# Experts' bias rows made one stage earlier, GpSimd's addition in four parts, 21 loads in GpSimd's queue, a new order

## What was changed

A set `GPSIMD_LOADS` names 21 loads, the 16 of the feed-forward weights and the five of `O0`, `K1`, `V1`, `Q1`, `O1`, that are issued in GpSimd's queue and counted by semaphores of their own. GpSimd adds the bias `b2` to the residual in four steps of one tile, `b2.0` to `b2.3`, where it was one step over all four. Two `scalar_tensor_tensor` operations on 128 x 1 columns become `tensor_scalar`. All six listings are in a new order; of that the diff below shows the places where the loads, the bias rows, the values' projection `V.0.3.1` and the first steps of each listing stand.

```diff
@@ -63,6 +63,7 @@
 NORMED = ((1, 0), (1, 3))
+GPSIMD_LOADS = tuple(f"{kind}{n}" for kind in "at" for n in range(8)) + ("O0", "K1", "V1", "Q1", "O1")
@@ -91,56 +92,57 @@
 LAYER0_MAXIMA = """
-    const opening ctx.1 V.0.0.0 load.c1 V.0.1.0 w.K0 V.0.2.0 V.0.3.0 s.norm0.0 s.norm0.1 load.K0 s.norm0.2 load.x0
-    n.norm0.0 n.norm0.1 load.c2 s.norm0.3 n.norm0.2 load.Q0 load.a2 V.0.3.1 V.0.2.1 ctx.2 n.norm0.3 V.0.0.1 K.0.1.1
-    load.a1 w.Q0 V.0.1.1 maskin X.0.0 K.0.0.2 X.0.1 load.a0 X.0.2 X.0.3 K.0.0.0 Q.0.0 Q.0.1 K.0.1.2 K.0.0.1
-    M.0.0.0.0 load.a4 M.0.0.3.1 M.0.0.0.1 abs.0 abs.1 K.0.1.0 M.0.1.3.1 M.0.0.3.0 K.0.2.2 abs.2 M.0.1.3.0 load.a3
...
+    const opening ctx.1 s.norm0.0 s.norm0.1 V.0.0.0 s.norm0.2 load.c1 n.norm0.0 load.x0 V.0.1.0 load.K0 load.c2
+    n.norm0.1 s.norm0.3 w.K0 n.norm0.2 load.Q0 V.0.2.0 load.a0 load.a1 n.norm0.3 V.0.3.0 V.0.2.1 ctx.2 V.0.0.1 X.0.0
+    load.a2 X.0.1 K.0.1.1 X.0.2 X.0.3 K.0.0.2 w.Q0 V.0.1.1 K.0.0.0 abs.0 Q.0.0 Q.0.1 K.0.1.2 K.0.0.1 M.0.0.3.0
+    load.a3 abs.1 M.0.0.2.1 K.0.2.2 M.0.0.0.1 Q.0.2 M.0.1.2.1 M.0.1.3.1 M.0.0.0.0 K.0.1.0 M.0.0.3.1 M.0.0.2.0
...
+    V.0.1.2 abs.7 M.0.2.2.1 M.0.3.3.1 M.0.2.0.1 V.0.0.2 M.0.3.0.1 M.0.3.1.1 maskin M.0.3.1.0 w.O0 V.0.2.2 load.t0
 """
 LAYER0_ATTENTION = """
-    S.0.0.0 means bo.0 tern.0 load.t0 S.0.0.1 load.t1 load.t2 W.0.0.0 S.0.0.2 maskrow W.0.0.1 tern.1 S.0.0.3 load.t3
-    rows.0.2 W.0.0.2 S.0.1.0 tern.2 W.0.0.3 N.0.0 load.t4 S.0.1.1 W.0.1.0 S.0.1.2 load.x1 W.0.1.1 tern.3 S.0.1.3
-    load.t5 W.0.1.2 rows.0.3 S.0.2.0 tern.4 W.0.1.3 N.0.1 S.0.2.1 load.t6 W.0.2.0 S.0.2.2 W.0.2.1 S.0.2.3 tern.5
-    W.0.2.2 S.0.3.0 W.0.2.3 S.0.3.1 N.0.2 W.0.3.0 tern.6 S.0.3.2 W.0.3.1 tern.7 N.0.3.0 load.t7 N.0.3.1 S.0.3.3
...
+    S.0.0.0 means bo.0 tern.0 bias.0 load.t1 S.0.0.1 W.0.0.0 load.t2 S.0.0.2 rows.0.2 tern.1 W.0.0.1 S.0.0.3 load.t3
+    W.0.0.2 S.0.1.0 W.0.0.3 maskrow load.t4 tern.2 S.0.1.1 load.x1 N.0.0 W.0.1.0 load.t5 S.0.1.2 tern.3 W.0.1.1
+    S.0.1.3 W.0.1.2 rows.0.3 S.0.2.0 tern.4 W.0.1.3 S.0.2.1 W.0.2.0 S.0.2.2 N.0.1 tern.5 W.0.2.1 S.0.2.3 load.t6
+    W.0.2.2 N.0.2 load.t7 S.0.3.0 W.0.2.3 tern.6 S.0.3.1 W.0.3.0 load.K1 S.0.3.2 tern.7 late.0 W.0.3.1 S.0.3.3
+    W.0.3.2 N.0.3.0 W.0.3.3 N.0.3.1 N.0.3.2 w.K1 P.0.0 P.0.1 O.0.0 s.norm2.0 N.0.3.3 n.norm2.0 O.0.1 O.0.2 C.0.0
...
 """
 LAYER0_NET = """
-    U.0.1 R.0.2 K.1.1.0 Z.0.0 b2 K.1.2.1 A.0.1 U.0.2 Z.0.1 load.V1 R.0.3 mask K.1.3.2 bias.1 K.1.0.1 G.0.0 load.Q1
...
+    U.0.1 load.V1 R.0.2 bias.1 Z.0.0 K.1.1.0 C.0.3 A.0.1 K.1.2.1 b2.2 U.0.2 Z.0.1 R.0.3 load.Q1 K.1.0.1 G.0.0 b2.3
+    A.0.2 U.0.3 Z.0.2 G.0.1 s.norm1.0 A.0.3 K.1.1.1 Z.0.3 G.0.2 s.norm1.1 s.norm1.2 n.norm1.0 n.norm1.1 w.V1
...
 """
 LAYER1_ATTENTION = """
-    S.1.1.0 rows.1.1 W.1.0.3 rows.1.2 S.1.1.1 rows.1.3 W.1.1.0 split.g1 load.g0 N.1.0 S.1.1.2 W.1.1.1 S.1.1.3
-    split.u1 W.1.1.2 load.u0 S.1.2.0 load.u2 W.1.1.3 load.d0 S.1.2.1 W.1.2.0 split.g0 S.1.2.2 W.1.2.1 S.1.2.3 N.1.1
-    W.1.2.2 split.u0 S.1.3.0 N.1.2 W.1.2.3 N.1.3.0 N.1.3.1 S.1.3.1 W.1.3.0 S.1.3.2 W.1.3.1 S.1.3.3 W.1.3.2 W.1.3.3
+    S.1.1.0 W.1.0.3 rows.1.2 N.1.0 S.1.1.1 W.1.1.0 split.g1 S.1.1.2 L.1.3 W.1.1.1 S.1.1.3 load.g0 W.1.1.2 load.u0
+    split.u1 rows.1.3 S.1.2.0 W.1.1.3 N.1.1 S.1.2.1 split.g0 W.1.2.0 S.1.2.2 W.1.2.1 S.1.2.3 split.u0 W.1.2.2
+    S.1.3.0 N.1.2 N.1.3.0 W.1.2.3 S.1.3.1 W.1.3.0 S.1.3.2 N.1.3.1 load.u2 W.1.3.1 S.1.3.3 W.1.3.2 gbias load.d0
+    N.1.3.2 W.1.3.3
 """
 EXPERTS = """
-    P.1.0 gbias load.d1 O.1.0 load.g2 P.1.1 s.normE.0 N.1.3.2 N.1.3.3 n.normE.0 split.d0 O.1.1 exlo split.u2 O.1.2
-    inputs split.d1 O.1.3 Gg.0 split.g2 exbias gate.0 split.g4 up.0 glu.0 load.d2 mix.0 Gg.1 gate.1 split.d2 Gu.0
...
+    P.1.0 O.1.0 P.1.1 s.normE.0 N.1.3.3 n.normE.0 load.d1 split.d0 load.g4 O.1.1 exlo load.g2 O.1.2 inputs split.u2
+    split.d1 O.1.3 Gg.0 Gu.0 gate.0 load.u3 Gg.1 split.g4 up.0 Gu.1 exbias mix.0 split.g2 load.d2 up.1 gate.1
...
 """
@@ -318,10 +320,12 @@
 
 
     load_landed = {s: sem(f"landed_{s}") for s in raw_slots}
+    fetched = {s: sem(f"fetched_{s}") for s in ("p0", "p1", "r0", "r1")}
     load_value = {}
     for name in every_load:
         earlier = [x for x in every_load[:every_load.index(name) + 1] if x not in ("c0", "V0")]
-        load_value[name] = 16 * sum(slot_of[x] == slot_of[name] for x in earlier)
+        load_value[name] = 16 * sum(slot_of[x] == slot_of[name] and (x in GPSIMD_LOADS) == (name in GPSIMD_LOADS)
+                                    for x in earlier)
     xz_landed, xres_landed, small_landed, rows_made = sem("xz_landed"), sem("xres_landed"), sem("small_landed"), sem("rows_made")
     late_landed, mask_landed, moe_landed, out_landed = sem("late_landed"), sem("mask_landed"), sem("moe_landed"), sem("out_landed")
     bo_landed, b2_landed, mask_in_landed = sem("bo_landed"), sem("b2_landed"), sem("mask_in_landed")
@@ -393,7 +397,7 @@
         eng.wait_ge(counter.sem, counter.at[event])
 
     def landed(eng, name):
-        eng.wait_ge(load_landed[slot_of[name]], load_value[name])
+        eng.wait_ge((fetched if name in GPSIMD_LOADS else load_landed)[slot_of[name]], load_value[name])
 
     def last_of(kind, layer):
         return [st for st in STEPS if st[0] == kind and st[1] == layer][-1]
@@ -502,7 +506,7 @@
                     sp.dma_start(xz, x_view).then_inc(xz_landed, 16)
                 elif st == ("load", "x1"):
                     sp.dma_start(xres[:, :, :], x_view).then_inc(xres_landed, 16)
-                elif st[0] == "load":
+                elif st[0] == "load" and st[1] not in GPSIMD_LOADS:
                     load(st[1])
                     if st[1] == "K0":
                         sp.dma_start(qkv_bias[:, :, :, :], a["qkv_b"]).then_inc(small_landed, 16)
@@ -522,7 +526,7 @@
                 elif st[0] == "maskin":
                     sp.dma_start(mask_u8[:, :], a["mask"]).then_inc(mask_in_landed, 16)
                 elif st == ("bias", 1):
-                    sp.wait_ge(b2_added, 1)
+                    sp.wait_ge(b2_added, NT)
                     sp.dma_start(idx_i[:, :], a["idx"]).then_inc(moe_landed, 16)
                     sp.dma_start(rw[:, :], a["rw"]).then_inc(moe_landed, 16)
                     sp.dma_start(db, a["db"]).then_inc(moe_landed, 16)
@@ -1245,7 +1249,7 @@
                 nc.vector.tensor_scalar(zback[:, col], zclip[:, col], 1.0 / 127.0, wmean[:, 0:1], ALU.mult, ALU.mult)\
                     .then_inc(zscale_made, 1)
                 dve.wait_ge(zscale_made, 4 * t + 4)
-                nc.vector.scalar_tensor_tensor(zmul[:, col], zrec[:, col], 127.0, rms[:, col], ALU.mult, ALU.mult)\
+                nc.vector.tensor_scalar(zmul[:, col], zrec[:, col], 127.0, rms[:, col], ALU.mult, ALU.mult)\
                     .then_inc(zmul_made, 1)
 
             def quantise_input(t):
@@ -1287,7 +1291,7 @@
                 nc.vector.tensor_scalar(gback[:, col], gclip[:, col], 1.0 / 127.0, wmean[:, 1:2], ALU.mult, ALU.mult)\
                     .then_inc(gscale_made, 1)
                 dve.wait_ge(gscale_made, 3 * t + 3)
-                nc.vector.scalar_tensor_tensor(gmul[:, col], grec[:, col], 127.0, grms[:, col], ALU.mult, ALU.mult)\
+                nc.vector.tensor_scalar(gmul[:, col], grec[:, col], 127.0, grms[:, col], ALU.mult, ALU.mult)\
                     .then_inc(gmul_made, 1)
                 dve.wait_ge(gmul_made, t + 1)
                 dve.wait_ge(gsum_made, t + 1)
@@ -1299,7 +1303,7 @@
                 nc.vector.tensor_scalar(gq, g_act[:, t % 2, :], ROUND + 127.0, -ROUND, ALU.min, ALU.add).then_inc(gq_made, 1)
 
             def net_residual(t):
-                dve.wait_ge(b2_added, 1)
+                dve.wait_ge(b2_added, t + 1)
                 dve.wait_ge(f2_done, t + 1)
                 nc.vector.scalar_tensor_tensor(xres[:, t, :], bank[ring_bank(f"D{t}")], gback[:, t:t + 1], xres[:, t, :],
                                                ALU.mult, ALU.add).then_inc(x2_made, 1)
@@ -1481,13 +1485,11 @@
                 pool.wait_ge(rms_step, 3 * t + 3)
                 nc.gpsimd.tensor_tensor(rms[:, col], rms[:, col], half[:, col], ALU.pow).then_inc(rms_made, 1)
 
-            def net_bias():
+            def net_bias(t):
                 pool.wait_ge(b2_landed, 16)
-                for t in range(NT):
-                    after(pool, z_made, ("norm2", t))
-                nc.gpsimd.tensor_tensor(xres[:, :, :], xres[:, :, :], b2_rows[:, :].unsqueeze(1).to_broadcast([P, NT, D]),
-                                        ALU.add).then_inc(b2_added, 1)
-                pool.wait_ge(b2_added, 1)
+                after(pool, z_made, ("norm2", t))
+                nc.gpsimd.tensor_tensor(xres[:, t, :], xres[:, t, :], b2_rows[:, :], ALU.add).then_inc(b2_added, 1)
+                pool.wait_ge(b2_added, t + 1)
 
             def hidden_norm(t):
 
@@ -1547,8 +1549,12 @@
                     after(pool, x_done, ("X", 1, KC - 1))
                     nc.gpsimd.memset(q_stack[96:97, :, :].bitcast(F32), MASKED_PAIR).then_inc(rows_made, 1)
```

(63 more changed lines are left out.)

## What the kernel has to compute

```
x = x + cross_attention(layernorm(x), ctx, W_Q, W_K, W_V, W_O, biases)            # 16 heads of 32, softmax over 512 keys
h = gelu(bitlinear(layernorm(x), w1, b1));  x = x + bitlinear(h, w2, b2)          # 512 -> 2048 -> 512
    # bitlinear(x, w, b): x is rmsnormed and rounded to 8 bits by row,
    # w is rounded to -1, 0, 1 after division by mean(|w|) of the whole matrix
x = x + cross_attention(layernorm(x), ctx, Wq, Wk, Wv, Wo, biases, key mask)
x = x + experts(layernorm(x))   # 8 experts, 2 named by router_indices for each position:
    # gate, up = x @ gate_up_proj[e] + gate_up_proj_bias[e]; gate = min(gate, 7); up = clip(up, -7, 7)
    # y += weight * (((up + 1) * gate * sigmoid(1.702 * gate)) @ down_proj[e] + down_proj_bias[e])
```

## Baseline

| | us |
|---|---|
| median of 3 runs | 437.47 |
| lowest, highest | 432.75, 476.15 |
| profiled execution, its own time | 435.15 |
| its span, slowest core (core 1) | 433.6 |
| spans of the 8 cores | 424.9 to 433.6 |
| granted clock, core 1 and the lowest and highest | 0.987; 0.987 to 1.000 |
| busy: TensorE, VectorE, ScalarE, GpSimd | 403.6, 337.3, 260.9, 54.8 |

### Profiler output for the unedited kernel

How to read it: one execution, slowest core, us unless ns; L and a number is a source line. 1 busy time by engine, 2 the same in 40 slices (tenths; PEclk the granted TensorE clock), 3 DMA queues, 4 the chain that set the end, 5 groups by cost and what they waited for, 6 DMA issues and landing times.

```text
span 433.6 us, 7236 instructions; the slowest of 8 cores (424.9 to 433.6 us)
## 1 busy us (share of the span) xinstructions
PE 403.6 (93%) x2833; PEld 192.7 (44%) x2833; DVE 337.3 (78%) x408; ACT 260.9 (60%) x309; POOL 54.8 (13%) x100
## 2 busy tenths in 40 slices
PE   2999999898999899999989998899999979999996
PEld 0445444344556434444445443335655423444443
DVE  2486499787797989989999668966059589988974
ACT  4464443349998921267684574548999484855730
POOL 9351000000000004323016300002000000000000
PEclk9999999998999999999999999969999999999999
DMA  7987989986477360634623561000043859795740
GB/s 215 296 266 187 245 188 230 231 254 234 150 240 223 99 192 27 121 97 141 138 94 118 165 152 40 0 0 4 5 152 142 223 191 343 244 308 206 275 153 24
DMA packets 44611, 71.66 MB, mean 165 GB/s; under 512 B 4169, under 2 KB 16458, under 8 KB 44450
## 3 DMA queue, kind: packets, MB, share of 16 engines
q1 hardware_dynamic: 44002, 70.15, 55.8%
q10 hardware_dynamic: 576, 1.05, 0.9%
HBM read 57.44 MB, written 1.05 MB: 135 GB/s over the span
## 4 chain that ended last, share of the span: by engine, by line
PE 72%; DVE 11%; ACT 6%; DMA 5%; issue 4%; POOL 1%; SPq 0%; DVEq 0%; ACTq 0%
PE banks L559 10%; PE banks L560 10%; PE banks L561 10%; PE banks L675 6%; PE banks L851 4%; ACT probs L1037 4%; PE banks L700 3%; PE banks L728 3%; PE banks L852 3%; PE banks L853 3%; DVE maxima L1169 3%; PE banks L795 3%; DMA w_hi<-in_gub 2%; PE banks L733 2%; DMA raw<-in_ctxT 2%
## 5 line engine op out<-in xcount | busy, mean ns | idle before, releaser
L1169 DVE TENSOR_REDUCE maxima<-banks 128x2 f32<-128x1024 f32 x64 | 74.6, 1217 | 9.4 <-PE banks L675 9.3
L1037 ACT ACTIVATE probs<-banks 128x1024 f32<-128x1024 f32 x64 | 61.9, 1025 | 4.3 <-PE banks L700 3.8
L989 ACT ACTIVATE stage<-banks,qkv_bias 128x512 f16<-128x512 f32 x32 | 22.0, 687 | 62.3 <-PE banks L561 59.4
L675 PE MATMUL banks<-k_stack,q_stack 97*128 97x512 f16 x128 | 34.2, 390 | 7.0 <-DVE maxima L1169 3.8
L728 PE MATMUL banks<-probs,v 128*32 128x128 f32 (+1 forms) x768 | 35.3, 318 | 2.6 <-ACT probs L1037 2.6
L700 PEld LDWEIGHTS banks<-q_stack,k_stack 99*128 99x128 f16 x384 | 25.5, 99 | 26.3 <-ACT probs L1037 17.9
L1410 DVE SCALAR_TENSOR_TENSOR stage<-banks,qkv_bias,stage 128x512 f16<-128x512 f32 x32 | 23.8, 746 | 16.9 <-ACT stage L989 16.9
L700 PE MATMUL banks<-q_stack,k_stack 99*128 99x128 f16 (+1 forms) x384 | 35.8, 240 | 1.1 <-ACT probs L1037 0.6
L559 PE MATMUL banks<-ctx_hl,w_hi 128*128 128x512 f16 x96 | 36.4, 379 | 0.0
L561 PE MATMUL banks<-ctx_hl,w_lo 128*128 128x512 f16 x96 | 36.4, 379 | 0.0
L560 PE MATMUL banks<-ctx_hl,w_hi 128*128 128x512 f16 x96 | 36.4, 379 | 0.0
(11 more groups left out here) (223 smaller groups left out, 820.7 us busy)
## 6 DMA issues: line engine op xcount, KB each, us to landing
k_stack<-stage SPq DMA_DIRECT2D x72, 128.0 KB, 3.5
raw<-in_gu SPq DMA_DIRECT2D x9, 1024.0 KB, 5.8
v<-in_gu SPq DMA_DIRECT2D x7, 1024.0 KB, 7.4
raw<-in_w1T SPq DMA_DIRECT2D x6, 1024.0 KB, 5.5
raw<-in_w2T SPq DMA_DIRECT2D x6, 1024.0 KB, 6.8
raw<-in_w SPq DMA_DIRECT2D x5, 1024.0 KB, 5.3
v<-in_dw SPq DMA_DIRECT2D x5, 1024.0 KB, 10.2
q_stack<-stage SPq DMA_DIRECT2D x24, 128.0 KB, 4.0
```

Of the source, the lines that this page charges most:

```text
L675: mm = nc.tensor.matmul(pairs[MAX_PAIR[st]][:, i, :], q_stack[0:ROWS_MAX, h, P * t:P * t + P], k_stack[0:ROWS_MAX, h, S * c:S * c + S], st ...
L989: nc.scalar.activation(stage[:, j % STAGES, 0, :], bank[pair_bank(st)], ACT.Identity, bias=bias)\
L1037: nc.scalar.activation(probs[:, i_st % 2, 2 * j:2 * j + 2, :], pairs[j][:, :, :], ACT.Exp, scale=SCALE).then_inc(exp_done.sem, 1)
L1169: nc.vector.tensor_reduce(maxima[:, g, 2 * j:2 * j + 2, t:t + 1].rearrange("p h o -> p (h o)"), pairs[MAX_PAIR[st]][:, :, :], AX, ALU.max) ...
```

## Expected

The prediction took TensorE to bound the kernel, busy for 403.6 of 433.6 us. It summed 435.15 - 2.5 - 1.5 - 1 + 1 to about 431 us and predicted 431.3 us, within 426.5 to 437.5.

## Timing with the edit

The edit cost 3.8% of the run time.

| | before | changed |
|---|---|---|
| median of all runs, us | 454.4 (4 runs) | 450.9 (4 runs) |
| lowest and highest, us | 432.75, 476.15 | 448.9, 452.96 |
| ratio, 95% interval | | 1.038, 1.032 to 1.044: slower |
| span of the profiled core, us | 433.6 (core 1) | 451.1 (core 6) |
| TensorE busy, idle, us | 403.6, 30.0 | 412.5, 38.6 |

The account below looks back on a forecast made before the run.

Parts of the forecast that it names:

- TensorE bounds this kernel, so a change of order can only win back gaps.: Whole kernel: TensorE is busy 403.6 of 433.6 us; three gaps of 4.3, 2.1 and 3.0 us lie where the change acts.
- the clock as a risk: Early stretch: part of the gain may be lost, as the slowest core's granted clock is already 0.987; no size given.
- 1 us of new gaps: GpSimd's queue: its descriptors and transfers meeting others, where DMA engines are already 92% busy, cost 1 us.
- About 2.5 us: End of second attention, 349 to 358 us: bias rows fetched and made earlier leave the chain, saving 2.5 of 3.0 us.
- 1.5 us: From 45 to 105 us: V.0.3.1 behind the first maxima lets VectorE begin them some 5 us earlier, saving 1.5 us.
- 1 us of the 2.1: From 140 to 155 us: the last rounded block's load, issued earlier outside SyncE's queue, saves 1 of 2.1 us.
- The strongest way to the other side: GpSimd issues late, 16 feed-forward blocks each arrive some 0.8 us late: about 446 us; slower by over 2% given 0.11.

## Review

### Why the prediction was wrong

The prediction said 431.3 us, slightly faster; the kernel took 450.9, slower by 3.8% (3.2 to 4.4%). The main cause is the move of the loads to GpSimd's queue. With the new order alone and all loads in SyncE's queue the median span of the cores of a die was 428.3 us, as in the kernel before (428.4 us on the same chip), and in the changed kernel 443.7 us; with the old order and 20 of the 21 loads in GpSimd's queue the ratio to the kernel before was 1.037 (1.024 to 1.050).

**"TensorE bounds this kernel, so a change of order can only win back gaps."** That holds for winning: 30.0 us of idle time were there, much of it at the start and the end. It left out losing. The change added 8.6 us of idle time on the slowest core, and there the gaps cost about twice their length, since the granted clock was 0.82 to 0.93 in the stretches that have most of them: TensorE's busy time for the same matmuls rose from 403.6 to 412.5 us (by the medians of the eight cores from 400.8 to 406.6). The prediction did name the clock as a risk, without a size.

**"1 us of new gaps" for the queue.** This is the step that failed: the price of issuing the loads from GpSimd, which no row showed, was put at 1 us, as if the queue were free but for some contention. Measured by landmarks against the new order alone, the queue costs 13.3 us, in three parts:

- 5.4 us before the first block is rounded (110.8 against 105.4 us). The loads of the first readings of the feed-forward weights start one by one, and the last is read at 98.9 in place of 94.6 us. Meanwhile the loads meet the 128 KB copies that stack K and Q. In the new order with SyncE's queue these copies hold ScalarE up by 0.0 us (median of the eight cores, 25 to 110 us), in the changed kernel by 4.8 us, and the first maximum is 2.6 us later. TensorE's own wait for them rises from 0.8 to 2.3 us. In the old order ScalarE waited 3.4 us for them with SyncE's queue and 4.3 us with GpSimd's, TensorE 0.3 and 6.5 us: the copies are waited for longer with the loads in GpSimd's queue in either order.
- 2.2 us in the rounding stage (46.2 against 44.0 us), because a load starts only when the one before it has landed. The cause is the length of GpSimd's descriptor ring: with 1536 in place of 1024 bytes GpSimd's waits by "issue", for nothing that the profile shows, fell from 100.1 to 4.1 us, and the stage took 43.6 us. How much of the ring one load fills no run shows; by the packet counts of the two pages a load is 272 packets in GpSimd's queue, 17 for each of 16 DMA engines, and 528 in SyncE's, 33 for each. The time did not follow (median core span 442.1 against 443.7 us): the earlier loads met the copies of K and Q, for which ScalarE then waited 10.2 us in place of 4.8, and the first maximum came 3.2 us later.
- 5.7 us from the second attention's inputs to the experts' (114.9 against 109.2 us). GpSimd must first make the last inverse standard deviation, then issue `O1`, which lands 9.0 us later; ScalarE, whose list has the splitting of `O1` ahead of the next projections, waits 5.9 us. With this one load back in SyncE's queue the stretch took 109.3 us. It is the load's place in the new order together with the queue: in the old order, with `O1` in GpSimd's queue as well, the stretch took 110.8 us, before 110.0.

That these parts add up is by landmarks of single executions, on two chips. With the rounded blocks and `K1` back in SyncE's queue the ratio was still 1.035, so the first part and the last stand without the second. The cause of the first part stays open: whether it is more the late first readings or more the slower copies was not separated, and with the longer ring the last reading came later still, at 101.2 us.

**"About 2.5 us" for the bias rows.** They were to be made before the last divisions, so that TensorE no longer waits behind their transfer. The wait was really on the path of the core that was read, but it was not worth this much: moving that step alone in the kernel before changed the median from 442.56 to 442.42 us, and the median core span from 430.7 to 429.8 us. The wait of 4.1 us and the gap of 3.0 us were those of one core in one execution; five of the eight cores had no gap there. A page is that of the slowest core, so it shows just the gaps that made it the slowest. Closing this one could have saved at most 2.9 us in that execution, where the next core's span was 430.7 us beside 433.6, and nothing in an execution without it.

**"1.5 us" for the projection V.0.3.1 behind the first maxima.** VectorE was to begin on the maxima some 5 us earlier. With the new order alone the first maximum came at 51.0 us in place of 52.2, 1.2 us earlier, not 5, and the first rounding at 105.4 in place of 106.0: 0.6 of the 1.5 us that were counted, by single executions.

**"1 us of the 2.1" for the last rounded block's load, "in a queue that SyncE's waits don't hold".** Not there. With the loads in SyncE's queue the last rounding began at 149.4 us, before at 148.6; with GpSimd's at 157.0. The loads were freed of SyncE's waits and got GpSimd's: each stood behind the landing of the one before.

**"The strongest way to the other side", 446 us.** This rival, that GpSimd issues late behind its own waits or while VectorE holds it up, had the direction right, and "slower by over 2%" was given 0.11. GpSimd's own waits are what made `O1` late; for the feed-forward blocks it was the wait for the load before to land, which the rival does not name. It priced these sixteen at 0.8 us each and left out `O1` and the clock. That VectorE holds GpSimd up is neither shown nor ruled out: from GpSimd's record of a load to its first packet it takes 1.5 to 4.7 us on core 6, and no run separates what the longer ones wait for.

The Trainium skill, "DMA: Bandwidth & Descriptors", section "Issuing engines are not separate DMA queues", says that all queues run on the same 16 DMA engines and that issuing from several saves only the sequencer's time. The traces agree that nothing is gained beyond that, and add a loss: with 20 loads moved to GpSimd's queue in the old order the kernel took 1.037 times as long. The same page of the Trainium skill, section "Anatomy of one DMA — SWDGE (gpsimd) path", gives 2.0 us and a byte term, from which 1 MiB is an estimate of 4.4 us; on the changed kernel's slowest core the 21 loads took 5.4 to 9.6 us to land, median 7.7, beside other traffic, and the measurement decides. The section "SWDGE vs HWDGE vs iDMA" of that page of the Trainium skill has GpSimd writing its descriptors into rings in SBUF, which is the ring whose length the run with 1536 bytes changed.

### What to carry to other kernels

A load moved to GpSimd's queue gets that engine's in-order waits, the room of a ring that may hold a single large load, and its transfers are no longer placed between the small copies of another queue; before moving one, list what stands ahead of it there and ask whether two fit. Where one in-order list already places the large loads between small copies that others wait for, that queue may be doing useful work: here it kept ScalarE's wait for the copies at 0.0 us in place of 4.8, though how much of the loss that made was not separated. And before counting a gap of the slowest core as gain, look at the same stretch on the other seven.

### What the runs showed of the hardware

- GpSimd's loads of 1 MB with a ring of 1024 bytes came strictly one after another (core 6): the next record starts 0.6 to 1.5 us after the last packet of the one before wherever its buffer is free, and the period was 5.7 to 9.9 us. With 1536 bytes the second load's record started 3.9 us before the last packet of the first.
- Removing a queue's serialisation can move a delay rather than remove it: with the longer ring ScalarE's waits for the stacking copies grew from 4.8 to 10.2 us (median of the cores) and the first maximum moved from 53.6 to 56.8 us.
- The granted clock of a core can fall within a stage, behind a gap (0.83 at 50 to 60 us, where TensorE idled 1.9 us, 1.00 in the ten microseconds before), so that about half of the added span of the slowest core came as longer matmuls (8.9 of 17.5 us). Not every gap does it: in the kernel before a core idled 3.0 us from 349 to 358 us and kept 1.00.
